# Writing the high and low parts of q and k into every third partition of a head's rows

### What does this kernel compute?

```python
q = _apply_rope(split_heads(x @ Wq.T + bq))
k = _apply_rope(split_heads(x @ Wk.T + bk))
scores = jnp.einsum('bhqd,bhkd->bhqk', q, k) / jnp.sqrt(jnp.float32(D_K))
scores = jnp.where(causal, scores, -jnp.inf)
attn = _my_softmax(scores, axis=-1)
ctx = jnp.einsum('bhqk,bhkd->bhqd', attn, v)
x = x + ctx @ Wo.T + bo
...
ys = _geglu(xf @ Ws1 + bs1) @ Ws2 + bs2
yr = jnp.einsum('end,ne->nd', yE, w)      # top 2 of 12 experts
x = x + ys + yr
```

### What does the change do?

The destination of each of the twelve transfers changes. Slot k of group j took partitions 32j + 8k to 32j + 8k + 7; it now takes partitions 32j + k, 32j + k + 3, and so on up to 32j + k + 21. The source, the bytes, the order and the number of the transfers stay. The 24 rows of a group hold the same values in another order, and both operands of each matmul are read from those same rows.

```diff
                         for k in slots:
                             first, step_ = ((0, 2), (0, 3), (1, 1))[k]
                             src = hl[j * HROWS:(j + 1) * HROWS, first:first + step_ + 1:step_, :]
-                            dst = qk[j * HROWS + k * DK:j * HROWS + (k + 1) * DK, pn]
+                            dst = qk[j * HROWS + k:j * HROWS + KROWS:3, pn]
                             sp.dma_start(dst.bitcast(F32), src.bitcast(F32)).then_inc(sem(f"kq{pair}"), 16)
```

### What did one profiled run look like?

The page is one execution under the profiler, slowest core; times in us unless marked ns, Lnnn a source line. Parts: engine busy times, 40 slices in busy tenths (PEclk is TensorE's granted clock), DMA queues, the critical chain, the costliest instruction groups (busy, mean ns, idle before and its releaser), DMA issues. The chain is left out here.

```text
span 663.8 us, 16604 instructions
## 1 busy us (share of the span) xinstructions
PE 517.4 (78%) x4582; PEld 387.5 (58%) x4583; DVE 424.5 (64%) x1147; ACT 316.0 (48%) x667; POOL 302.6 (46%) x511
## 2 busy tenths in 40 slices
PE   1377588878897888888868788497999999999920
PEld 0244355555565555565545444356999999999910
DVE  3245275777777667766765242666878888888815
ACT  1102254555655545655544643343666666666610
POOL 3315033566666565555552524243444444444436
PEclk9999697999999889988987987698999999999975
DMA  7337421343333344333340001861122212111137
GB/s 215 42 41 235 142 44 39 56 70 64 71 61 55 56 64 65 60 55 56 64 75 11 30 20 33 328 207 29 40 57 58 57 53 59 55 53 55 47 124 256
DMA packets 43222, 53.15 MB, mean 80 GB/s; under 512 B 7490, under 2 KB 35207, under 8 KB 42801
## 3 DMA queue, kind: packets, MB, share of 16 engines
q1 hardware_dynamic: 32992, 36.24, 24.2%
q0 software_dynamic: 4960, 13.82, 6.8%
q10 hardware_dynamic: 5232, 2.63, 1.4%
HBM read 26.04 MB, written 12.14 MB: 58 GB/s over the span
## 5 line engine op out<-in xcount | busy, mean ns | idle before, releaser
L784 DVE TENSOR_REDUCE m<-mx 128x6 f32<-128x768 f32 x128 | 122.3, 956 | 99.1 <-PE mx L1132 96.8
L612 ACT ACTIVATE prob<-st 128x768 f32<-128x768 f32 x128 | 103.8, 811 | 131.2 <-PE st L1128 129.1
L573 POOL DMA_INDIRECT ydram<-yo,xr x75 | 74.1, 987 | 107.5 <-ACT yo L733 104.6
L1121 PE MATMUL st<-qk 26*128 26x256 f32 (+1 forms) x512 | 59.4, 309 | 61.0 <-DMA qk<-mT 26.7
L1121 PEld LDWEIGHTS st<-qk 26*128 26x128 f32 x512 | 41.2, 194 | 93.6 <-issue 32.4
L1125 PE MATMUL mx<-qk 24*128 24x128 f32 (+1 forms) x512 | 68.8, 349 | 13.7 <-DMA qk<-hl 8.9
L477 POOL DMA_INDIRECT routed<-pay,pos_i x64 | 65.2, 1018 | 18.8 <-issue 18.6
L722 ACT ACTIVATE gl<-fgl 128x384 f32<-128x384 f32 x75 | 39.4, 525 | 51.6 <-DVE fgl L1043 51.6
L1361 PE MATMUL pv<-we,actT 128*128 x450 | 62.4, 275 | 1.2 <-ACT actT L726 1.2
L1361 PEld LDWEIGHTS pv<-we,actT 128*128 128x128 f32 x450 | 60.6, 191 | 1.7 <-issue 1.7
L1150 PE MATMUL pv<-prob,vaug 128*18 128x256 f32 (+1 forms) x1024 | 57.7, 346 | 0.0
(11 more groups left out here) (161 smaller groups left out, 1194.9 us busy)
## 6 DMA issues: line engine op xcount, KB each, us to landing
qk<-hl SPq DMA_DIRECT2D x192, 64.0 KB
xr<-routed SPq DMA_DIRECT2D x77, 65.0 KB, 1.8
we<-in_we POOLq DMA_DIRECT2D x1, 4608.0 KB, 17.4
be_row<-in_be SPq DMA_DIRECT2D x1, 4608.0 KB, 19.8
be_row<-ydram SPq DMA_DIRECT2D x16, 256.0 KB, 5.0
we<-in_we SPq DMA_DIRECT2D x1, 2304.0 KB, 8.3
x2T_all<-x2T SPq DMA_DIRECT2D x16, 128.0 KB, 2.1
out<-be_row ACTq DMA_DIRECT2D x8, 256.0 KB, 3.5
```

Source lines behind the costliest of these rows:

```text
L573: gp.indirect_dma_start(out=ydram, out_offset=bass.IndirectOffsetOnAxis(ap=xr[:, k, D:D + 1].bitcast(U32), axis=0), in_=yo[:, k, :], in_of ...
L612: sc.activation(prob[:, c % 4], st[:, :, 0:PCOLS], ACT.Exp).then_inc(sem("exp"), 1)
L784: ve.tensor_reduce(m3[:, c // 4, first:first + 2, :], mx[:, :, 0:3 * P].rearrange("p b (k c) -> p b k c", k=3), AX.X, ALU.max, negate=True ...
L1121: mm(st[:, jj, cols], qk[rows, p, g, 1, keys], qk[rows, p, g, 0, kb * P:S], start=(kb == 0), stop=False)
```

### How long did it take before?

| | |
|---|---|
| median of 3 runs | 662.71 us (658.84 to 668.9) |
| profiled execution, its own time | 665.98 us |
| span of its profile | 663.8 us |
| mean granted TensorE clock | 0.925 |
| TensorE busy | 517.4 us (78%) |
| VectorE busy | 424.5 us (64%) |
| ScalarE busy | 316.0 us (48%) |
| GpSimd busy | 302.6 us (46%) |
| hl transfers to qk | 192, 64.0 KB each |

### What was expected?

The prediction took TensorE in the attention stage, waiting at each step's head for qk transfers, to set the pace. Counting 70% of 36.2 us of waits, 662.7 - 25 = 638 us, shaded to 641 for issue; range 628 to 661.

### What happened to the run time?

Change in run time: -4.7%.

The changed kernel takes 630.27 us (627.98 to 634.98) against 663.61 us (658.84 to 668.9) for the kernel before in the same comparison: ratio 0.953, 95% interval 0.9442 to 0.9617. The span of its profile is 629.1 us against 663.8.

What follows compares the result with a forecast made beforehand.

Steps and rivals of the forecast that it cites:

- neighbours as destination make the packets slow: In the qk burst, eight neighbouring destination partitions, on two ports, were taken to cause 9.3 GB/s per busy engine against 21.5.
- the source side as the alternative: Alternative limit on the qk transfers: if the source side sets their rate, nothing changes, 662 us; within 2% had chance 0.27.
- a packet rate 1.3 times higher would do: In the burst, packets at even 1.3 times today's rate would let the queue keep up with its issues.
- both waits at a step's head: TensorE's waits for transfers before the scores: first scores some 1.7 us earlier, then 0.91 us gone, 2.6 us in such a step.
- 70%: Share of the 36.2 us of score waits counted as gained, 25 us; some end in DVE waits or transfer latency.
- a backlog of the queue: At a step's head the last copy lands over 4.5 us after its issue ends; backlog, not issue, sets that end.
- the sum: Waits ended by transfers before the score matmuls over the attention stage: 26.7 + 9.5 = 36.2 us.
- the next limit, the issue of transfers: After the waits go, issue was expected to give back some gain: 638 us shaded to 641.

### Why was the prediction right, and which of its terms were off?

The forecast was 641 us with a range of 628 to 661, faster than the 662.7 before; 630.27 was measured, ratio 0.953 with an interval of 0.9442 to 0.9617. The way and the mechanism were right; the gain was forecast at 21.7 us and measured at 33.3. The time lies near the lower end of the range.

The main cause of the gain: before, each transfer that copies the high and low parts of q and k into the tile of the score matmuls wrote eight neighbouring partitions, so its packets ran at 9.3 GB/s for a busy transfer engine, and twelve such transfers, one batch step's burst, fell behind their issue. The scores that wait for the last one started 4.6 us after its issue ended; with every third partition it lands within 2.2 us, and TensorE no longer waits at the head of a step. The idle time that transfers end before the score matmuls fell from 36.2 to 9.8 us.

**That neighbours as destination make the packets slow.** This was taken and not shown when it was forecast, with the source side as the alternative. In a kernel that only makes transfers, from the same source, sixteen copies took 19.32 us to neighbours that move on as here, 12.14 us to every third partition and 7.61 us to every fourth. It is shown, and it is the destination. It is not distance as such: eight copies to four rows took 11.86 us to every 32nd and 7.40 to every fourth. What fits all of them is the number of rows of one transfer on the most loaded port. The Trainium skill (SBUF — State Buffer, Door 1: The DMA port swizzle) has four neighbours, and those 32 further, on one port of about 27 GB/s; by that rule, the trace agrees, with 53 GB/s for copies to eight neighbours on two ports and 26 GB/s to four on one. Twelve copies at the measured 1.21 us each take 14.5 us, an estimate, where their issues take 10.3 us; that is the backlog.

**That a packet rate 1.3 times higher would do.** The rate in the burst rose 2.2 times, from 9.3 to 20.3 GB/s for a busy engine. Less would indeed have done: with only the two head groups whose copies end the burst changed, six transfers of twelve, the kernel took 632.89 us, and with two thirds of the transfers on every second partition and one third left on neighbours 633.24 us. By the copies alone (11.74 us for sixteen to every second partition, 19.32 to neighbours) that mixture runs at about 1.35 times the rate before, an estimate, so a factor near the forecast's is borne out.

**That both waits at a step's head go, and VectorE's reduction becomes the limit of the first.** Right to the row: the first scores start at 187.56, and the reduction before them ends at 187.51. Of the 36.2 us of waits the forecast counted 70% as gained, 25 us. The waits for transfers fell by 26.4 us, and idle time ended by VectorE rose from 21.9 to 25.2, so 23.1 us were gained. That the 70% came out so close is in part luck. The 36.2 us held one wait of 9.4 us while the pipeline fills, which is not the wait at a step's head and kept 8.5 us; the other waits went almost whole (26.8 us before, 1.3 after), with no need of a discount for transfer latency.

**That the waits come from a backlog of the queue and not from each copy's own landing.** With the head groups changed whose copies come ahead of the maxima, the waits for the maxima vanished, though the transfers of the maxima were not changed, and 13 waits of 0.8 us for the last copies stayed, 643.4 us. These last copies, unchanged, were awaited until 3.25 us after their issue ended in place of 4.56. With the other head groups changed, nearly all waits for transfers vanished, 632.89 us. So what stands ahead in the queue delays the copies behind it.

**What was left out of the sum.** Two terms. The first is the fill of the pipeline: TensorE's first matmul on qk starts at 30.27 us instead of 33.78, 3.5 us sooner, since it waits for a whole burst of transfers. The forecast summed only the waits on the score matmuls, and not those on the matmuls of the maxima, which have this one (8.9 us before, 5.0 after). The second is TensorE's granted clock. In five steps before, from 207.5 to 310 us, a stretch at 1.2 GHz stood in the step, with a clock of 0.92 and 17.52 us of busy TensorE in 20.5 us, against 16.66 us in as long a window at 1.00; those steps took 20.38 us and the ones without 19.35. No step between 90 and 298.8 us has such a stretch after. At 1.03 us for each of five steps that is some 5 us, but both kernels have further stretches outside these steps that this leaves out.

The whole can be read up to the last score matmul, which starts at 378.0 us before and at 346.8 after, 31.2 us earlier, with the same matmuls ahead of it. TensorE was idle for 91.54 us of that time before and 64.96 after, 26.6 us less: the 23.1 us on the scores, 3.9 us on the maxima, less some small waits. It was busy 4.6 us less for the same work, at a mean clock of 0.94 before and 0.96 after, and that is what the clock gave. That the shorter waits cause the steady clock was not shown. For it speaks that the clock was 1.00 from 90 to 298.8 us or further in all four kernels with faster transfers, the one that kept waits of 0.8 us included; against a simple rule speaks that before, idle times of about the same length (1.88 and 1.80 us, at 201.93 and 221.81 us) stood ahead of stretches at 2.4 and at 1.2 GHz.

**What was taken off the gain and did not come.** The forecast took 3 us off its gain for what the next limit, the issue of transfers, would give back. Nothing of it shows: a step has 17.42 us, its issues cost the same 0.73 us each, and the last lands in time.

The rest of the profile's difference of 34.7 us, 3.5 us, lies behind the attention (285.8 us before, 282.3 after) and is not explained. The three kernels with only part of the change have 285.1 to 285.4 us there, as before, so I do not count it as the change's.

### What carries over to other kernels?

When a queue's transfers land later than their issues plus some 2 us, compare GB/s for each busy transfer engine with another stretch of the same trace: 9.3 against 21.5 told here that the packets and not the issues were slow. It is a sign and not a measure: with a third of the transfers left on neighbours the share of the busy engines, 0.21 over a burst, was that of the full change, 0.20. Then count how many destination rows of one transfer lie in the same block of four partitions (or 32 further); two in place of four cut sixteen copies from 19.3 to about 12 us. If a contraction sums over these rows, their order is free. Here only the transfers of the pair of head groups that ends the burst needed it, as the wait ahead had slack: with only the two head groups changed whose copies come last, six transfers of twelve, the gain was 663.44 - 632.89 = 30.6 us, against 33.3 for all.

### What was not expected of the hardware?

- Transfers that move on by eight partitions from one to the next overlap little when both queues are at the same slot: 62 GB/s in the middle of sixteen, against 53 for always the same eight.
- The source counts as well. From eight neighbouring partitions to every fourth, sixteen copies took 24.08 us and SyncE's eight issues 17.15 us; from 32 partitions they took 7.61 and 5.79. The packets were as many, 1152, but the tile was another and its layout too, so the number of source partitions is the likely cause and not the only difference.
- Spreading eight rows over six blocks of four (every third, 12.14 us) brought nothing over spreading them over four (every second, 11.74 us): the time goes with the most rows on one port.
